# A four-direction state-space layer: diagonal orders first, inputs gathered at the start, no DMA after the last scan, and C rows spread in fp32 by four 64x64 blocks

**Profiler page.** How to read it: one execution, slowest core, us unless ns; L and a number is a source line. 1 busy time by engine, 2 the same in 40 slices (tenths; PEclk the granted TensorE clock), 3 DMA queues, 4 the chain that set the end, 5 groups by cost and what they waited for, 6 DMA issues and landing times. The chain is left out here.

```text
span 565.8 us, 7955 instructions; the slowest of 8 cores (552.7 to 565.8 us)
## 1 busy us (share of the span) xinstructions
PE 460.8 (81%) x2898; PEld 219.2 (39%) x2898; DVE 424.5 (75%) x423; ACT 294.6 (52%) x557; POOL 345.9 (61%) x228
## 2 busy tenths in 40 slices
PE   6994787778778577998777567978889999998996
PEld 4331111111111111453111103415767787886884
DVE  2758999999999888789999999895244346543542
ACT  2667845774564854545776344441135428652463
POOL 3177899599968899997959999882410051000400
PEclk9997799999979975589987977889899999997889
DMA  8438937566759835857745799841260000000000
GB/s 211 111 86 211 216 112 196 131 168 150 194 135 230 203 95 149 182 151 185 184 111 152 182 232 236 203 105 57 56 210 25 0 2 3 1 1 1 2 2 15
DMA packets 24327, 69.26 MB, mean 122 GB/s; under 512 B 6432, under 2 KB 8416, under 8 KB 24032
## 3 DMA queue, kind: packets, MB, share of 16 engines
q1 hardware_dynamic: 23392, 67.18, 48.1%
q0 software_dynamic: 896, 1.57, 1.2%
HBM read 66.05 MB, written 1.90 MB: 120 GB/s over the span
## 5 line engine op out<-in xcount | busy, mean ns | idle before, releaser
L956 POOL TENSOR_TENSOR m_dBx<-m_dtx,m_brep 128x1024 f32<-128x1024 f32 x94 | 219.1, 2355 | 26.1 <-DVE m_hst L1096 19.6
L744 ACT ACTIVATE m_dA<-m_dt,m_aneg 128x512 f32<-128x512 f32 x180 | 119.0, 684 | 122.8 <-DVE m_hst L1100 92.0
L1100 DVE TENSOR_TENSOR_SCAN m_hst<-m_dA,m_dBx 128x1024 f32<-128x1024 f32 x60 | 136.8, 2280 | 5.5 <-ACT m_dA L744 2.8
L521 PE MATMUL m_acc<-m_hst,ident 64*64 64x512 f32 x768 | 123.2, 717 | 14.3 <-POOL m_hst L943 6.3
L502 PE MATMUL m_crep<-m_cpart,m_pick 128*128 128x512 bf16 x168 | 59.3, 440 | 61.0 <-DVE m_hst L1076 56.2
L1076 DVE TENSOR_TENSOR m_hst<-m_hst,m_crep 128x1024 f32<-128x1024 f32 x84 | 100.6, 1198 | 8.8 <-PE m_crep L502 8.7
L1658 POOL COPY t_xw<-t_xnp 97x100 f32<-97x100 f32 (+2 forms) x66 | 15.9, 298 | 101.3 <-DVE t_xnp L1784 101.3
L502 PEld LDWEIGHTS m_crep<-m_cpart,m_pick 128*128 128x128 bf16 x168 | 10.2, 101 | 133.3 <-DVE m_hst L1076 106.1
L521 PEld LDWEIGHTS m_acc<-m_hst,ident 64*64 64x64 f32 x768 | 22.1, 148 | 68.8 <-issue 40.2
L1107 DVE TENSOR_TENSOR_SCAN m_hst<-m_dA,m_hst,m_dBx 128x512 f32<-128x512 f32 x30 | 38.5, 1283 | 1.7 <-ACT m_dA L744 0.8
L1103 DVE TENSOR_TENSOR_SCAN m_hst<-m_dA,m_dBx 128x512 f32<-128x512 f32 x30 | 36.5, 1216 | 1.2 <-POOL m_dBx L956 1.2
(11 more groups left out here) (275 smaller groups left out, 722.8 us busy)
## 6 DMA issues: line engine op xcount, KB each, us to landing
m_brep<-bc SPq DMA_DIRECT2D x192, 256.0 KB, 4.8
m_dAx<-bc SPq DMA_DIRECT2D x24, 256.0 KB, 5.4
t_table<-in_table SPq DMA_DIRECT2D x1, 1526.0 KB, 10.4
m_cw<-in_convw SPq DMA_DIRECT2D x2, 672.0 KB, 7.0
t_table<-in_table SPq DMA_DIRECT2D x1, 1045.5 KB, 12.5
m_brep<-in_x SPq DMA_DIRECT2D x2, 384.0 KB, 3.8
m_cres<-m_bcs SPq DMA_DIRECT2D x6, 128.0 KB, 3.7
feat<-m_fe SPq DMA_DIRECT2D x4, 192.0 KB, 2.8
```

Of the source, the lines that this page charges most:

```text
L521: mm = pe.matmul(half(acc, b)[LO * h:LO * h + LO], ident[rows, rows], half(hst[rows, g % H_RING, :], h), start=s == 0, stop=s == NS - 1)
L744: nc.scalar.activation(dA_half(q), half(dt[:, i % DT_RING, :], h), ACT.Exp, scale=aneg[:, t, j, s:s + 1]).then_inc(dA_done, 1)
L956: pool.tensor_tensor(dBx[:, g % B_RING, :], dtx[:, i % DTX_RING, :], brep[:, g % R_RING, :], ALU.mult).then_inc(dBx_done, 1)
L1100: dve.tensor_tensor_scan(out, dA[:, a:a + L], inp, 0.0, ALU.mult, ALU.add).then_inc(scan_done, 1)
```

**Old kernel.**

| | before |
|---|---|
| time, median of 3 runs | 563.73 us (563.42 to 564.12) |
| profiled execution | 567.6 us; span of the slowest core 565.8 us |
| spans of the eight cores | 552.7 to 565.8 us |
| granted TensorE clock, by core | 0.896 to 0.941 (0.896 on the slowest) |
| busy: TensorE, VectorE, GpSimd, ScalarE | 460.8, 424.5, 345.9, 294.6 us |
| C row, bf16 one-hot, 128x512 (L502) | x168, mean 440 ns |
| sum over states, 64x64 fp32 blocks (L521) | x768, mean 717 ns, overlapping |
| VectorE scan of 128x1024 (L1100) | x60, mean 2280 ns |
| VectorE product with the C row (L1076) | x84, mean 1198 ns |

**Task.**

```python
x = x + mamba4(gn(x))            # this layer is what the change touches
x = x + full_attention(gn(x)); x = x + neighbourhood_attention(gn(x)); ...   # unchanged

def mamba(tokens, p):            # tokens [1024, 96]; 4 orders: row, column, diagonal, anti-diagonal
    tn = layernorm(tokens) * lw + lb
    xh, z = split(tn @ in_proj.T)                     # 192 + 192 channels
    xh = silu(causal_conv4(xh) + cb)
    dtr, Bm, Cm = split(xh @ x_proj.T)                # 12, 16 and 16 rows
    dt = softplus(dtr @ dt_proj.T + dt_bias)
    for each state s in 16:                           # a scan over the 1024 tokens
        h_s = scan(exp(dt * A_s), dt * xh * Bm_s)
    y = (sum_s h_s * Cm_s + xh * D) * silu(z)
    return y @ out_proj.T

gate = sigmoid((row + col + diag_back + anti_back) / 4);  mamba4 = gn(x) * gate
```

**Modification.** Turn 0 now holds the two diagonal orders, turn 1 rows and columns. The raw tokens, laid out on the host in both orders side by side (`xt2`), are gathered at the start of the kernel by eight indirect DMAs; normalization is folded into the centering matrix (`cdr`, `shift`), and each of the two orders is centered and scaled for itself. Rows and columns are normalized as side jobs in steps 3 to 12. Features of turn 0 are stored at step 64 and gathered back at steps 75 to 78; the products of turn 1 are accumulated as an image, in steps 82 to 89 for two tiles and after the last scan for the third. C rows lie in partitions 32 to 63 and 96 to 127 of `bcs` in fp32 and are spread by four one-hot blocks; the residual arithmetic for C and its copies go. The first B row comes from TensorE as well. `POOL_C` loses step 78; convolution taps of turn 1 are done in 18 steps instead of 24.

```diff
-SPLUS = {1: -1, 2: 15, 3: 37, 4: 47, 5: 65}
+SPLUS = {1: -1, 2: 9, 3: 37, 4: 47, 5: 65}
-CONV_AT = {at + tap: (n, tap) for n, at in enumerate([3, 7, 11, 17, 21, 25]) for tap in range(TAPS)}
+CONV_AT = {at + k: (n, taps) for n, at in enumerate([11, 14, 17, 20, 23, 26]) for k, taps in enumerate([(0, 1), (2,), (3,)])}
-PRE_AT = {82 + 2 * n + q: (n, q) for n in range(4) for q in range(2)}
+PRE_AT = {82 + 4 * h + k: (h, k) for h in range(2) for k in range(4)}
-POOL_C = [26, 37, 40, 58, 61, 78, 81, 84, 87, 90, 93, 94]
+POOL_C = [26, 37, 40, 58, 61, 81, 84, 87, 90, 93, 94]
...
 # TensorE
+            def one_hot(base, s, i, h, t, dst):
+                rows = slice(base, base + BC)
+                return pe.matmul(dst[LO * i:LO * i + LO], pickf[rows, s, i:i + 1].broadcast_to([BC, LO]), half(bcs[rows, t, :], h),
+                                 start=True, stop=True)
...
-                for h in range(2):
-                    mm = pe.matmul(half(crep, h), pick[:, s, :, :].rearrange("p i m -> p (i m)"), half(cpart[:, t, :], h),
-                                   start=True, stop=True)
+                for i in range(2):
+                    for h in range(2):
+                        mm = one_hot(C_ROWS[h], s, i, h, t, half(crep, h))
...
-                for h in range(2):
-                    for b in range(2):
-                        rows = slice(LO * b, LO * b + LO)
-                        mm = pe.matmul(half(acc, b)[LO * h:LO * h + LO], ident[rows, rows], half(hst[rows, g % H_RING, :], h),
+                for b in range(2):
+                    for h in range(2):
+                        own = slice(LO * b, LO * b + LO)
+                        mm = pe.matmul(half(acc, b)[LO * h:LO * h + LO], ident[own, own], half(hst[own, g % H_RING, :], h),
                                        start=s == 0, stop=s == NS - 1)
...
+            def image(h, k, dst, tiles, part, stop=False):
+                if k == 0:
+                    rows = slice(LO * h, LO * h + LO)
+                    for n in tiles:
+                        mm = pe.matmul(dst[0:C, part], wout[rows, 1, n, 0:C], half(y[rows, n, :], 0)[:, part], start=n == 0, stop=False)
+                    return mm
...
+                    done = range(TILES - 1)
+                    if k == 0:
+                        image(h, 0, work, done, slice(0, HALF))
+                    if k == 1:
+                        image(h, 1, work, done, slice(0, HALF)).then_inc(near_mm, 1)
+                    if k == 2:
+                        pe.wait_ge(back_in[h], 16 * (KT // 2))
+                        image_back(h, 0, work)
+                        pe.wait_ge(near_mm, h + 1)
+                        image(h, 2, work, done, slice(0, HALF))
+                    if k == 3:
+                        image_back(h, 1, work).then_inc(pre_mm, 1)
...
 # after the last scan: the third tile into the image, then the sigmoid
+            pe.wait_ge(gated, TILE_COUNT)
+            last_tile(0, 0)
+            last_tile(0, 1).then_inc(near_mm, 1)
+            pe.wait_ge(near_mm, 3)
+            last_tile(0, 2)
+            pe.wait_ge(gated, TILE_COUNT + 1)
+            last_tile(1, 2).then_inc(near_mm, 1)
+            pe.wait_ge(near_mm, 4)
+            last_tile(1, 0)
+            last_tile(1, 1)
...
 # GpSimd, first of all
+            for kt in range(KT):
+                pool.indirect_dma_start(gat[:, kt, :, :].rearrange("p w c -> p (w c)"), None, d["xt2"],
+                                        bass.IndirectOffsetOnAxis(idx[:, kt:kt + 1], 0)).then_inc(gat_in[kt // (KT // 2)], 16)
...
 # VectorE, the first product
-            dve.wait_ge(chi_done, 1)
-            dve.tensor_tensor(cres[:, :], cres[:, :], cpart[:, 0, :], ALU.subtract).then_inc(csub_done, 1)
-            dve.wait_ge(brep_in[0], 32)
-            dve.tensor_tensor(dBx[:, 0, :], dtx[:, 0, :], brep[:, 0, :], ALU.mult).then_inc(first_dBx, 1)
+            dve.wait_ge(first_b_mm, 1)
+            dve.tensor_tensor(dBx[:, 0, :], dtx[:, 0, :], first_b, ALU.mult).then_inc(first_dBx, 1)
```

More of the change, by code:

```diff
@@ L38 @@
 PRMS = PRM_W + TAPS
-XPW = 2 * BC + 2 * RANK + 1
+DT_ROW, ONE_ROW = 2 * BC, 2 * BC + 2 * RANK
+DT_END = ONE_ROW + 1
+C_ROWS = [BC, 3 * BC]
+XPW = P
 CB = C + 1
@@ L129, in mamba @@
         xn = sb("m_xn", [C, L])
-        fe = sb("m_fe", [P, TURNS, KT, 2, C])
+        fe = sb("m_fe", [P, KT, 2, C])
         cdev = sb("m_cdev", [C, 2, C])
-        one = sb("m_one", [XR, 1])
+        cdr = sb("m_cdr", [C, C])
+        shift = sb("m_shift", [C, 1])
+        spread = sb("m_spread", [C, L])
+        one = sb("m_one", [XPW, 1])
         minus = sb("m_minus", [P, 1])
@@ L217, in mamba @@
         wconv_done = sem("m_wconv_done")
[L218 to L224, removed]
+        turn_mm = sem("m_turn_mm")
+        turn_act = sem("m_turn_act")
+        turn_dve = sem("m_turn_dve")
+        cdr_done = sem("m_cdr_done")
+        shift_mm = sem("m_shift_mm")
+        shift_done = sem("m_shift_done")
+        center_mm = sem("m_center_mm")
+        center_done = sem("m_center_done")
+        spread_mm = sem("m_spread_mm")
+        spread_log = sem("m_spread_log")
+        spread_done = sem("m_spread_done")
+        row_done = sem("m_row_done")
+        gat_in = [sem(f"m_gat_in{h}") for h in range(2)]
         a_step = sem("m_a_step")
@@ L276, in mamba @@
         pre_done = sem("m_pre_done")
-        back_in = [sem(f"m_back_in{n}") for n in range(KT // 2)]
+        near_mm = sem("m_near_mm")
+        back_in = [sem(f"m_back_in{h}") for h in range(2)]
         img_mm = sem("m_img_mm")
@@ L283, in mamba @@
         block = ctx.enter_context(nc.Block())
-        tn = seq[0:C, 0, PAD:PAD + L]
-        col = seq[0:C, 1, PAD:PAD + L]
-        tn_w, col_w = tn.rearrange("c (h w) -> c w h", w=HW), col.rearrange("c (w h) -> c w h", w=HW)
+        tn = [seq[0:C, w, PAD:PAD + L] for w in range(2)]
+        row, col = seq[0:C, 2, PAD:PAD + L], seq[0:C, 3, PAD:PAD + L]
         def place(g):
@@ L364, in _ @@
             store_bc(0)
-            load_b(0)
-            sp.wait_ge(brep_in[0], 32)
             load_b(1)
             load_b(2)
-            store_c(0)
             sp.wait_ge(xn_done, 2)
             load_b(3)
-            for g in range(R_RING, STEPS):
+            load_b(R_RING)
+            store_c(0)
+            for g in range(R_RING + 1, STEPS):
                 if g == STORE_AT:
@@ L375, in _ @@
                     store_c(1)
-                sp.wait_ge(first_dBx if g == R_RING else dBx_done, max(g - R_RING, 1))
+                if g == FEAT_AT:
+                    for n in range(KT // 2):
+                        sp.wait_ge(fe_done, n + 1)
+                        sp.dma_start(d["feat"][2 * n * P:2 * (n + 1) * P].rearrange("(k p) c -> p k c", p=P),
+                                     fe[:, 2 * n:2 * n + 2, :, :].rearrange("p k i c -> p k (i c)")).then_inc(feat_out, 16)
+                sp.wait_ge(dBx_done, g - R_RING)
                 load_b(g)
@@ L438, in _ @@
             pe.wait_ge(pad_set, 2)
[L439 to L444, removed]
-            for h in range(2):
[L446 to L456, removed]
+            for h in range(2):
+                pe.wait_ge(tn_done, 2 * h + 2)
+                for j in range(DVE_TILES):
+                    project(j, h, 0)
+                    mm = project(j, h, 1)
+                    if h:
+                        mm.then_inc(first_mm, 2)
             pe.wait_ge(wconv_done, 2)
@@ L541, in output, with image_back @@
                 return mm
-            def turn_tokens(u, dst):
-                way, h = divmod(u, 2)
-                pe.wait_ge(gat_in[way], 16 * KT)
-                for kt in range(KT // 2):
-                    mm = pe.transpose(dst[0:C, bass.ts(kt, P)], gat[:, way, KT // 2 * h + kt, :], ident[:, :])
-                mm.then_inc(gat_mm, 1)
+            def image(h, k, dst, tiles, part, stop=False):
[4 more added lines that the diff above has]
+                    return mm
+                t = h if k == 1 else 1 - h
+                rows = slice(LO * t, LO * t + LO)
+                ways = slice(HW // 2 * t + part.start // HW, HW // 2 * t + part.stop // HW)
+                for n in tiles:
+                    taken = half(y[rows, n, :], 1)[:, part].rearrange("c (w h) -> c w h", h=HW)
+                    mm = pe.matmul(dst[0:C].rearrange("c (h w) -> c w h", w=HW)[:, ways, :], wout[rows, 1, n, C:2 * C],
+                                   taken[:, :, HW // 2 * h:HW // 2 * (h + 1)], start=False, stop=stop)
+                return mm
+            def image_back(h, i, dst):
+                for k in range(KT // 2):
+                    out = dst[0:C, bass.ts(k, P)]
+                    if i:
+                        mm = pe.matmul(out.rearrange("c (h w) -> c h w", w=HW), back[:, KT // 2 * h + k, 1, :],
+                                       ident[:, :].rearrange("p (h w) -> p h w", w=HW)[:, :, ::-1], start=False, stop=k == KT // 2 - 1)
+                    else:
```

(157 more changed lines are left out.)

288 lines of the change are left out of this document (117 added, 171 removed).

**Forecast.** One chain per loop step, about 3.5 us of VectorE, bounds at full clock; TensorE is late at low clock. From 563.7: tail -14.5, attention +1, head -2, loop +9 give 557, rounded down to 556 us for POOL steps; range 546 to 567.

**Effect.** New time over old: 1.094, so slower.

The changed kernel took 622.05 us (median of four runs, 614.40 to 624.84) against 563.92 us before (563.42 to 565.35): a ratio of 1.094, with a 95% interval of 1.085 to 1.102. The ratio is taken without those executions in which one die was held back or the time lay over 1.5% above the fastest, which for the changed kernel leaves 614.40 and 619.55 us. The forecast was 556 us, faster. Some programs spread widely from run to run, so several runs are compared by the median of the eight cores of the profiled execution (the "median core") as well.

A forecast was written before the change was run, and what follows sets the result against it.

The forecast's parts named there:

- A C row costs 1.09 us at the full clock, and VectorE still bounds there: State loop: four fp32 blocks take 1.09 us instead of 0.60, within VectorE's about 3.5 us per step.
- Fewer low-clock stalls give back about 3: State loop: fewer stalls at low clock return about 3 us, leaving 9 us lost in the loop.
- The way to the other side: Loop: clock falls, two sums take 2 x 1.99 us, exceeding VectorE's 3.5; 0.5 us or more in 50 steps; 572 us, slower 0.16.
- Larger side jobs cost 12 us in the loop: Loop: six double-tap steps delayed about 0.8 us each, six large image steps 1 to 2 us each; 5 plus 7 us.
- Tail, 14.5 us saved: Last gating to last statistics: 24.1 us become some 9.5 us, saving 14.5 us.
- The attention was to be 1 us longer: Attention: lost warming work may give back 1 us of the saving.
- Head, 2 us saved: Before and in first scans: later projections, but no B row from DRAM, residual arithmetic or its stalls; 2 us off.
- The projections were to be 3 us later: Head: centering two gathered orders instead of one and its copy delays the projections about 3 us.

**Why the prediction was wrong.**

The main cause: the change spreads the C rows in fp32 by blocks that read 32 rows of the array. With these TensorE's granted clock stays at its half level, 1.2 GHz, for 132.5 us of the loop on the median core instead of 27.5 us (pieces of 5 us with a granted clock of 0.55 or less). In the changed kernel with 64 rows read by each block, 32 of them with weight zero, and no other change to the loop, the time was 572.2 us instead of 622.05. The kernel before with nothing but fp32 blocks of 32 rows took 619.8 us, and with blocks of 64 rows 562.1 us. Why the rows that a block reads act on the clock stays open.

Point by point:

- **A C row costs 1.09 us at the full clock, and VectorE still bounds there: right.** It took 1.09 us, and from 160 to 200 us VectorE was busy 39.86 of 40 us.
- **"Fewer low-clock stalls give back about 3": wrong, and this step failed.** The prediction has no row for this term; it seems to take TensorE at work for longer as enough to hold the clock, and it priced the blocks of the C row as those of the sum, though they read 32 rows and those of the sum 64. In the trace TensorE was busy 80.00 of 80 us from 240 to 320 us, and the clock in its two halves was 0.50 and 0.57. VectorE's wait for the C row grew from 8.7 to 57.3 us. The clock went with the rows that the blocks read: with 32, 33, 40 and 64 rows, of equal durations, the time at half clock was 137.5, 60, 42.5 and 17.5 us. The Trainium skill, "TensorE: Matmul & The Clock Gate", "What's actually happening", puts it as a clock set by "how busy the PE has been recently"; this trace, busy 100% at the half clock, does not agree if busy means that instructions run without a gap in the records.
- **The way to the other side was the one that came, but with too small a price.** It was the clock falling, so that C row and sum take 2 x 1.99 us, and it said 572 us with a chance of 0.16. The two did take 3.8 us. Its own terms, 50 steps at 0.5 us on top of 556 us, make 581 us and not 572. What it lacked is that the low clock holds for long, and that a side job stands beside the two in many steps: 1.98, 1.98 and 2.87 us in a row, 6.6 us a step instead of 3.5. So the steps that wait were fewer and dearer, 34 waits of 1.7 us on average on the slowest core.
- **Larger side jobs cost 12 us in the loop: near, for the loop as a whole.** With 64-row fp32 blocks in both kernels, first to last scan took 337.0 us on the median core in the changed kernel and 326.4 us in the kernel before, 10.6 us for all that the change does in the loop beside the C rows. Only 3.3 us of it are VectorE's longer wait for the C row. Its wait for `dBx` from GpSimd grew from 2.0 to 6.9 us and that for the decay from ScalarE from 2.6 to 5.6 us, which the prediction did not name.
- **Tail, 14.5 us saved: right.** From the start of the last scan to the last statistics it was 28.8 us and is 13.9 us. The attention was to be 1 us longer; it was 1.1 us shorter on the median core, and 4.9 us on the slowest.
- **Head, 2 us saved: wrong by 16 us.** The projections were to be 3 us later. The first scan begins 14.1 us later on the slowest cores, at 61.91 instead of 47.82 us, and the loss is all before the projections: the last half of the normalized tokens is ready at 33.98 us, where the last copy was at 19.82 us. From there to the first scan it is 27.9 and 28.0 us, so the B row from TensorE and the dropped residual bring no net gain there. First scan to third scan is 8.8 us instead of 10.9. The last copy before:

```profile
18.73 1.09 DVE L1013 COPY m_seq<-m_seq 96x320 f32<-96x320 f32 x1
```

  The timeline after shows why the head is late. The eight gathers are issued from 5.65 us on, about 1.2 us apart, and land 6.9 us after their issue in the median. TensorE waits 8.71 us for the gathered rows:

```profile
17.23 1.06 PE L407 MATMUL m_acc<-ident,m_fe 128*96 128x128 f32 x4 [8.71 <-DMA m_fe<-in_xt,m_idx]
...
26.87 0.56 ACT L726 COPY m_crow<-m_acc 96x512 f32<-96x512 f32 x1
...
33.23 0.75 DVE L1034 SCALAR_TENSOR_TENSOR m_seq<-m_dA,m_shift,m_dBx 96x512 f32<-96x512 f32 x1 [0.49 <-ACT m_dBx L735]
...
61.91 2.29 DVE L1117 TENSOR_TENSOR_SCAN m_hst<-m_dA,m_dBx 128x1024 f32<-128x1024 f32 x1
```

  and then two orders pass one after the other through ScalarE, the second half of the tokens only from 26.87 us on.

Head and tail thus cancel (+14.1 and -14.9 us). What is left is the loop's 6.5 us on the median core (330.5 to 337.0) once the clock is held. This agrees with the 572 us that the changed kernel took both with bf16 C rows and with 64-row blocks, against 567 to 568 us of the kernel before beside them. It also means that the forecast of 556 us would have been missed with the clock held: the 16 us of the head alone lead from 556 to 572 us.

**What to carry to other kernels.**

When a matmul is put in another form, ask not only for its duration but for how many rows of the array it reads and what its neighbours read: a one-hot or small-K matmul can be widened with zero weights at no cost in duration, and here that was worth 50 us of 622 (37 us on the span of the median core). Look at the granted clock by stretch beside TensorE's busy time; 100% busy at 0.50 was the mark of this here. And a step whose TensorE time doubles at the half clock must be compared with the bounding engine at that clock, side job included: at 6.6 us against 3.5 us, each further us at half clock cost about 0.4 us (42 us more of waits in 105 us more of half clock, median core). The length of the low stretches is another matter, as the matmuls of 64 rows had the same durations and the clock came back. Last, a transfer moved to the start of a kernel is only free if nothing waits for it there: here it made the first scan 14 us later.

**What the runs showed of the hardware.**

- The clock can stand at its half level for long under matmuls without a gap in the records: 0.50 from 235 to 310 us on the slowest core, with TensorE busy all of it. Which of the two levels prevailed depended on the rows read: 0.839 on the mean with 32 rows, 0.944 with 64, on the median core, with the time of each matmul the same (median 637 and 639 ns).
- A C row in blocks of 32 rows takes 0.15 us more at the half clock than one in blocks of 33 or 40 rows until the sum in blocks of 64 rows begins (1.91 against 1.76 us), and 0.11 us more at the full clock (1.02 against 0.91 us; medians of the steps on cores 0 and 3). The Trainium skill, "TensorEngine Tiling (Array Packing)", "Key Properties", says that "Mode switching requires drain"; the traces agree, with these delays.
- Rows with weight zero count for the clock: of the 64 rows read, 32 had no other weight, and they took the clock of the median core from 0.839 to 0.944. What flowed into these rows was other data and not zeros; with zeros it was not tried.
